# A graph network of four layers: the order of the front and a further set of identity products

## What was changed

`WARM` has a fifth entry of four. In TensorE's list the value products of group 0 stand ahead of its scores; identity products stand between queries, keys and values of group 0 and on both sides of the queries of group 1; the set ahead of the first transposes is gone from there. In VectorE's list the normalised rows of group 1 no longer stand behind the values of group 0. Farther back some pieces change places.

```diff
--- before.py
+++ after.py
@@ -19,7 +19,7 @@
 HID = 3
 IN_FLIGHT = 3
 
-WARM = [12, 4, 4, 4]
+WARM = [12, 4, 4, 4, 4]
 
 WHOLE = [0, 1]
 
@@ -71,8 +71,8 @@
         "load_w:12 load_w:13 store:0 store:1 store:2 store:3 ",
     "pool":
         "root1:0 x_plus_bo:0 root1:1 x_plus_bo:1 root1:2 x_plus_bo:2 probs0:0 probs1:0 root1:3 split_hi:4 split_hi:5 "
-        "probs0:1 probs1:1 root2:0 split_hi:6 x1_plus_b2:0 probs0:2 split_hi:7 split_hi:8 root2:1 probs1:2 split_hi:9 "
-        "split_hi:10 x1_plus_b2:1 root2:2 probs0:3 gate_biases:0 probs1:3 split_lo:10 root_0:0 x_plus_bo:3 affine_0:0 "
+        "probs0:1 probs1:1 root2:0 x1_plus_b2:0 split_hi:6 probs0:2 split_hi:7 root2:1 probs1:2 split_hi:8 split_hi:9 "
+        "split_hi:10 x1_plus_b2:1 root2:2 probs0:3 gate_biases:0 probs1:3 x_plus_bo:3 split_lo:10 root_0:0 affine_0:0 "
         "root2:3 root_0:1 split_hi:11 x1_plus_b2:2 x1_plus_b2:3 root_1:0 affine_0:1 split_lo:11 root_1:1 maskT:0 "
         "root_0:2 affine_1:1 affine_1:0 affine_0:2 root_2:0 split_hi:12 maskT:1 split_hi:13 root_0:3 root_2:1 "
         "split_hi:14 root_1:2 split_lo:12 affine_1:2 affine_0:3 split_lo:13 split_lo:14 root_1:3 affine_1:3 r_sigmoid:0 "
@@ -81,8 +81,8 @@
     "act":
         "nxT:0 edges:0 q:0 k:0 edges:1 nxT:1 exps0:0 q:1 k:1 exps1:0 split_hi:2 split_hi:3 nxT:2 split_hi:0 "
         "probT_act0:0 split_hi:1 probT_act1:0 exps0:1 att:0 exps1:1 q:2 k:2 probT_act0:1 probT_act1:1 exps0:2 att:1 "
-        "n2T:0 nxT:3 exps1:2 gelu0:0 gelu1:0 q:3 gelu2:0 probT_act0:2 k:3 gelu3:0 probT_act1:2 n2T:1 att:2 gelu0:1 "
-        "exps0:3 gelu1:1 xT_out_0:0 gelu2:1 gelu3:1 q_0:0 n2T:2 exps1:3 exps_0:0 xT_out_0:1 probT_act0:3 probT_0:0 "
+        "n2T:0 nxT:3 exps1:2 gelu0:0 q:3 k:3 probT_act0:2 gelu1:0 gelu2:0 gelu3:0 probT_act1:2 n2T:1 att:2 gelu0:1 "
+        "gelu1:1 exps0:3 gelu2:1 xT_out_0:0 gelu3:1 q_0:0 n2T:2 exps1:3 exps_0:0 probT_act0:3 xT_out_0:1 probT_0:0 "
         "gelu0:2 probT_act1:3 q_0:1 att:3 apply_0:0 exps_0:1 xT_out_1:0 probT_0:1 gelu1:2 q_1:0 gelu2:2 apply_0:1 "
         "gelu3:2 xT_out_1:1 n2T:3 exps_1:0 q_1:1 probT_1:0 xT_out_0:2 gelu0:3 exps_1:1 q_0:2 gelu1:3 apply_1:0 "
         "probT_1:1 gelu2:3 xT_out_2:0 gelu3:3 exps_0:2 probT_0:2 apply_1:1 q_2:0 xT_out_0:3 xT_out_2:1 apply_0:2 q_0:3 "
@@ -93,12 +93,12 @@
         "apply_2:3 Y_hi1:2 new_rows:0 hT:3 Y_hi2:2 Y_hi3:2 Y_hi0:3 Y_hi1:3 Y_hi2:3 Y_hi3:3 new_rows:1 oT:2 r_tanh:2 "
         "apply_3:0 apply_3:1 oT:3 z_tanh:2 n_tanh:2 r_tanh:3 z_tanh:3 n_tanh_a:3 n_tanh_b:3 ",
     "dve":
-        "stats1:0 apply1:0 edge_bias:0 stats1:1 v:0 apply1:1 peaks0:0 edge_bias:1 masks:0 stats1:2 peaks1:0 shares0:0 "
+        "stats1:0 apply1:0 edge_bias:0 stats1:1 apply1:1 peaks0:0 edge_bias:1 stats1:2 v:0 masks:0 peaks1:0 shares0:0 "
         "apply1:2 stats1:3 shares1:0 split_lo:2 split_lo:3 v:1 nx_split:2 probT_dve0:0 peaks0:1 probT_dve1:0 split_lo:0 "
-        "peaks1:1 split_lo:1 shares0:1 split_lo:4 shares1:1 x1:0 probT_dve0:1 apply1:3 peaks0:2 probT_dve1:1 apply2:0 "
-        "peaks1:2 split_lo:5 n2_split:0 nx_split:3 shares0:2 v:2 x1:1 split_lo:6 shares1:2 split_lo:7 hid_split0:0 "
-        "hid_split1:0 v:3 probT_dve0:2 masks:1 apply2:1 probT_dve1:2 hid_split2:0 n2_split:1 peaks0:3 hid_split3:0 "
-        "peaks1:3 x2:0 att_lo:2 hid_split0:1 split_lo:8 hid_split1:1 x1:2 xT_split_0:0 hid_split2:1 apply2:2 "
+        "peaks1:1 split_lo:1 shares0:1 split_lo:4 shares1:1 x1:0 probT_dve0:1 apply1:3 peaks0:2 apply2:0 probT_dve1:1 "
+        "peaks1:2 split_lo:5 n2_split:0 nx_split:3 shares0:2 v:2 x1:1 split_lo:6 split_lo:7 hid_split0:0 hid_split1:0 "
+        "shares1:2 probT_dve0:2 v:3 apply2:1 probT_dve1:2 masks:1 n2_split:1 hid_split2:0 peaks0:3 hid_split3:0 "
+        "hid_split0:1 att_lo:2 x2:0 peaks1:3 hid_split1:1 x1:2 split_lo:8 xT_split_0:0 hid_split2:1 apply2:2 "
         "hid_split3:1 shares0:3 n2_split:2 peaks_0:0 x2:1 y_0:0 shares1:3 probT_dve0:3 shares_0:0 split_lo:9 "
         "xT_split_0:1 probT_dve1:3 residual_0:0 att_lo:3 peaks_0:1 y_0:1 hid_split0:2 x1:3 xT_split_1:0 shares_0:1 "
         "residual_0:1 hid_split1:2 apply2:3 hid_split2:2 peaks_1:0 y_1:0 hid_split3:2 xT_split_1:1 n2_split:3 x2:2 "
@@ -115,12 +115,12 @@
         "gated_nh:3 result:2 n_before_tanh_a:3 kept:3 n_before_tanh_b:3 blend_a:3 blend_b:3 stats_3a:3 stats_3b:3 "
         "result:3 ",
     "pe":
-        "warm:0 warm:2 nx_turned:0 q:0 warm:1 k:0 scores:0 v:0 nx_turned:1 q:1 warm:3 k:1 fuse:0 nx_turned:2 fuse:1 v:1 "
-        "probs_turned0:0 scores:1 probs_turned1:0 attend:0 q:2 wo:0 k:2 probs_turned0:1 scores:2 probs_turned1:1 v:2 "
-        "attend:1 n2_turned:0 nx_turned:3 wo:1 up0:0 v:3 q:3 probs_turned0:2 up1:0 k:3 up2:0 down0:0 up3:0 "
-        "probs_turned1:2 scores:3 n2_turned:1 attend:2 down1:0 up0:1 down2:0 down3:0 up1:1 turned_0:0 wo:2 down0:1 "
-        "up2:1 down1:1 up3:1 q_0:0 n2_turned:2 down2:1 scores_0:0 down3:1 y_0:0 probs_turned0:3 turned_0:1 up0:2 "
-        "probs_turned_0:0 probs_turned1:3 attend_0:0 q_0:1 attend:3 y_0:1 scores_0:1 wo:3 turned_1:0 up1:2 "
+        "warm:0 nx_turned:0 q:0 warm:2 k:0 warm:1 v:0 scores:0 nx_turned:1 warm:3 q:1 warm:4 k:1 fuse:0 nx_turned:2 "
+        "fuse:1 v:1 probs_turned0:0 scores:1 probs_turned1:0 attend:0 q:2 wo:0 k:2 probs_turned0:1 scores:2 "
+        "probs_turned1:1 v:2 n2_turned:0 attend:1 nx_turned:3 wo:1 up0:0 q:3 k:3 probs_turned0:2 up1:0 v:3 up2:0 "
+        "down0:0 up3:0 probs_turned1:2 scores:3 n2_turned:1 down1:0 attend:2 up0:1 down2:0 up1:1 down3:0 wo:2 up2:1 "
+        "turned_0:0 down0:1 down1:1 up3:1 q_0:0 n2_turned:2 down2:1 scores_0:0 down3:1 y_0:0 probs_turned0:3 turned_0:1 "
+        "up0:2 probs_turned_0:0 probs_turned1:3 attend_0:0 q_0:1 attend:3 y_0:1 scores_0:1 wo:3 turned_1:0 up1:2 "
         "probs_turned_0:1 down0:2 attend_0:1 q_1:0 up2:2 y_1:0 scores_1:0 up3:2 down1:2 turned_1:1 n2_turned:3 down2:2 "
         "down3:2 q_1:1 probs_turned_1:0 turned_0:2 up0:3 scores_1:1 attend_1:0 q_0:2 up1:3 y_1:1 scores_0:2 y_0:2 "
         "probs_turned_1:1 up2:3 turned_2:0 attend_1:1 down0:3 up3:3 down1:3 down2:3 down3:3 probs_turned_0:2 q_2:0 "
```

## The computation

```python
# layer 0: encoder, 8 heads of 32
nx = ln(x) ; q, k, v = nx @ wq + bq, nx @ wk + bk, nx @ wv + bv
scores = q @ k.T / sqrt(32) + where(adj > 0, 0.1 * adj, -inf)      # per head
x1 = x + softmax(scores) @ v @ wo + bo
x  = x1 + gelu(ln(x1) @ w1 + b1) @ w2 + b2
# layers 1: twice   x = ln(x + masked_softmax(q k.T) @ x @ Wc.T)
# layer 2:          x = ln(x + masked_softmax(Q K.T) @ x Wv Wo + bo)
# layer 3: mean of neighbours per label (4 labels), linear, relu, GRU gates, layer norm
```

## Where the time went without the edit

| | before |
|---|---|
| median of 3 runs | 262.41 us (261.17 to 262.75) |
| the profiled execution: its time, its span | 259.84 us, 258.1 us |
| spans of cores 0 to 7 | 255.5, 257.9, 257.8, 256.6, 255.7, 258.1, 256.6, 256.4 us |
| TensorE / VectorE / ScalarE / GpSimd busy | 93% / 76% / 60% / 51% |

### Profiler output for the unedited kernel

One profiled execution on the slowest core, in us unless ns is written; L12 is line 12 of the kernel. 1 busy time (PEld: TensorE's weight loads), 2 busy tenths in 40 slices (PEclk: granted clock), 3 DMA queues, 4 the chain that ended last, 5 costly groups with the idle time before them and its releaser, 6 DMA issues.

```text
span 258.1 us, 5303 instructions; the slowest of 8 cores (255.5 to 258.1 us)
## 1 busy us (share of the span) xinstructions
PE 239.3 (93%) x1960; PEld 223.3 (87%) x1960; DVE 195.0 (76%) x559; ACT 153.7 (60%) x407; POOL 130.7 (51%) x160
## 2 busy tenths in 40 slices
PE   7767978989999999999999999999999999999971
PEld 7646857879999989999999999899999998899970
DVE  1239198989898787997699757969878765798585
ACT  1337689695667697857975577482453356444420
POOL 1213574739440368671281999877855360015521
PEclk9997999999999999999999999999999999999997
DMA  5887960000400000200000600000000000000211
GB/s 143 223 222 203 299 199 3 3 0 0 145 24 1 3 0 3 83 1 3 0 3 1 244 3 0 4 0 0 3 0 0 3 0 3 0 3 3 81 41 41
DMA packets 6889, 12.81 MB, mean 50 GB/s; under 512 B 592, under 2 KB 4688, under 8 KB 6736
## 3 DMA queue, kind: packets, MB, share of 16 engines
q1 hardware_dynamic: 6864, 12.48, 16.2%
HBM read 11.43 MB, written 1.05 MB: 48 GB/s over the span
## 4 chain that ended last, share of the span: by engine, by line
PE 67%; ACT 13%; DVE 10%; POOL 4%; issue 3%; DMA 1%; DVEq 0%; SPq 0%; POOLq 0%
PE bank L1173 15%; PE bank L1175 14%; PE bank L1174 14%; PE bank L1167 14%; ACT prob L660 6%; PE bank L1162 3%; PE bank L1280 2%; DMA cols<-in_cols 1%; DVE hid_lo L827 1%; PE bank L1263 1%; POOL maskT L576 1%; DVE prob L918 1%; ACT q L702 1%; ACT L682 1%; DVE stats L811 1%
## 5 line engine op out<-in xcount | busy, mean ns | idle before, releaser
L504 POOL TENSOR_SCALAR var<-mv 128x2 f32<-128x2 f32 x16 | 3.8, 236 | 54.3 <-DVE mv L815 48.4
L532 POOL TENSOR_TENSOR prob<-prob,share_e 128x1024 f32<-128x1024 f32 x8 | 16.4, 2053 | 17.8 <-DVE share_e L927 17.8
L660 ACT ACTIVATE prob<-prob,shift_e 128x128 f32<-128x128 f32 x64 | 24.8, 394 | 0.4 <-DVE shift_e L918 0.3
L682 ACT ACTIVATE hid_lo_full<-bank,cols 128x256 f32<-128x256 f32 x32 | 13.5, 472 | 14.4 <-PE bank L1175 14.3
L811 DVE BATCH_NORM_STATS2 stats<-X 128x6 f32<-128x256 f32 x44 | 16.5, 418 | 7.2 <-DMA cols<-in_cols 4.8
L729 ACT ACTIVATE X<-X,offset,rstd 128x256 f32<-128x256 f32 x28 | 15.3, 595 | 8.6 <-POOL offset L512 8.6
L1173 PE MATMUL bank<-xT_hi,w_lo 128*128 128x256 f32 x64 | 18.7, 293 | 0.1
L1173 PE MATMUL bank<-w_hi,hid_lo 128*128 128x256 f32 x64 | 18.7, 292 | 0.0
L1173 PE MATMUL bank<-n2T_hi,w_lo 128*128 128x256 f32 x64 | 18.6, 290 | 0.1
L1175 PE MATMUL bank<-w_hi,hid_hi 128*128 128x256 f32 x64 | 18.0, 281 | 0.0
L1174 PE MATMUL bank<-w_lo,hid_hi 128*128 128x256 f32 x64 | 18.0, 281 | 0.0
(11 more groups left out here) (182 smaller groups left out, 927.8 us busy)
## 6 DMA issues: line engine op xcount, KB each, us to landing
w_lo_full<-in_w SPq DMA_DIRECT2D x11, 512.0 KB, 5.3
first_raw<-in_w SPq DMA_DIRECT2D x2, 512.0 KB, 5.3
w_hi_full<-in_w SPq DMA_DIRECT2D x2, 512.0 KB, 7.3
rows<-in_rows SPq DMA_DIRECT2D x1, 1024.0 KB, 8.7
out_rows<-X SPq DMA_DIRECT2D x3, 256.0 KB, 2.2
X<-in_x SPq DMA_DIRECT2D x2, 256.0 KB, 4.4
X<-in_x SPq DMA_DIRECT2D x1, 512.0 KB, 7.4
adj_in<-in_adjT SPq DMA_DIRECT2D x1, 512.0 KB, 4.0
```

The costliest lines, as they stand in the source:

```text
L532: pool.tensor_tensor(p_, p_, share.unsqueeze(2).broadcast_to([P, HEADS, P]), ALU.mult).then_inc(ev["prob"], 1)
L660: last = act.activation(p_, p_, ACT.Exp, bias=shift[:, h:h + 1], scale=-1.0, accum_out=total[:, h:h + 1])
L682: last = act.activation(hid_of(g, p)[0][:, j, :], bank[6][:, j * TOK:(j + 1) * TOK], ACT.Gelu, bias=col("b1", 2 * p + j))
```

## A guess before measuring

TensorE (93% of the span) was taken as the bound, leaving only the front to gain: 1.4 + 1.2 + 0.5 - 0.3 = 2.8 us where the clock was lost, about 2.7 for the slowest core. Forecast 259.7 us, range 257.6 to 262.3.

## Timing with the edit

New time over old: 0.9916, so faster.

| | before | after |
|---|---|---|
| median of 11 runs each | 261.74 us (260.07 to 262.75) | 259.73 us (257.06 to 260.77) |
| ratio to before, 95% interval | | 0.9916 [0.9888, 0.9944] |
| the profiled execution: its time, its span | 259.84, 258.1 us | 258.90, 257.1 us |
| spans of cores 0 to 7 in it | 255.5, 257.9, 257.8, 256.6, 255.7, 258.1, 256.6, 256.4 | 254.1, 255.0, 255.1, 257.1, 254.4, 254.6, 255.5, 254.5 us |

What follows compares the result with a forecast made beforehand.

Steps and rivals of the forecast that it cites:

- The late rows hold up the second group: Front, VectorE: group 1's normalised rows no longer wait behind values 0, so TensorE turns group 1 1.4 us earlier.
- The clock is held in the queries of the second group: Queries of group 1: identity products cover the wait for ScalarE; clock held, queries save 1.2 us, products behind them about 0.5.
- The additional products cost about 0.3 us: Front, TensorE: the additional four identity products cost about 0.3 us net, as they move rather than all add.
- the prediction's two terms: Front: 1.4 us gained by rows no longer waiting for values 0, less about 0.3 us for the additional identity products.
- its sum for a core that kept its clock: Front, on cores keeping their clock before queries of group 1: a gain of 1.4 us.
- The strongest way to the other side: Before queries 0: TensorE idles, clock falls, about 3 us lost against 1.4 gained, 264.0 us; slower by over 1%: 0.09.
- The slowest core gains about 2.7 us: Whole span: the three cores that lost their clock had the longest spans, so the slowest should gain about 2.7 us.
- the 2.8 of the sum: Front, on a core that lost its clock: 1.4 + 1.2 + 0.5 - 0.3 = 2.8 us gained.
- The reshuffles farther back are neutral: Behind the front: the pieces that change places there were taken as neutral, neither gaining nor costing time.

## Looking back

### Why the prediction was right in sum and off in several of its terms

The main cause of the gain is the order of the front, not the identity products. With the value products of the first group ahead of its scores on TensorE, the normalised rows of the second group ahead of the first group's values on VectorE, and the identity products left in their old places, the kernel took 257.5 us against 261.2 before (ratio 0.987); the changed kernel took 259.7 against 261.7 (0.992). With the identity products and their places alone it took 260.1 against 261.2 (0.997, interval up to 1.0005).

*The late rows hold up the second group: right, but the term was too small.* The prediction gave 1.4 us for rows that no longer wait for the values of the first group. The order alone brings the second group's transposes 2.75 us nearer to the first's (11.90 to 9.15 us). The sum had missed that TensorE waited a second time, 0.93 us ahead of the scores for the keys to be read out by ScalarE; value products put there fill that wait. With only the rows moved on VectorE the distance is 10.26 us, 1.64 less, near the predicted term; with only the value products moved on TensorE it is 9.54 us, 2.36 less. Each alone gave 257.6 to 257.8 us against 261.7 before.

*The clock is held in the queries of the second group: right, but it needed only one of two parts.* Before, three cores of eight ran them at 3.04 to 3.16 us; after, all run them at 1.97. The prediction put this to the identity products that cover the wait. They do suffice: with them alone, the rows as late as before, all eight cores ran these queries at 1.96 to 1.97 us. But so does the order alone, with no identity product in that place. TensorE was busy 1.37 to 1.88 of the four microseconds from 17 to 21 us before, 2.26 to 2.57 with the products alone and 2.79 to 3.35 with the order alone. Busy windows of the kernel before, core 0 (clock kept) and core 5 (clock lost from about 22 us on; stretch, its length, busy us and instructions of PE, PEld, DVE, ACT, POOL, granted clock, DMA share, GB/s):

```profile
17.00:21.00 4.00, 1.38 (x8) 0.75 (x7) 3.57 (x20) 1.90 (x6) 1.27 (x1) 1.00 0.92 247
...
17.00:21.00 4.00, 1.88 (x10) 1.16 (x8) 2.74 (x18) 0.65 (x2) 1.27 (x1) 1.00 0.73 207
```

The Trainium skill, "TensorE: Matmul & The Clock Gate", section "What's actually happening", says that the lower clock is the state of rest and that activity releases it. The trace agrees between kernels, where more work in the gap went with a kept clock. It does not say which core of one kernel loses it: the three that did were busy 1.57 to 1.88 us in those four, the five that did not 1.37 to 1.42.

*The additional products cost about 0.3 us: too little.* The set between the keys and the values of the first group lies on the path, since with the new order no wait is left there for it to fill. It costs 0.95 us (core 0: second group's transposes 10.10 us after the first's with it, 9.15 without). With the old order the same place was a wait, and the set cost nothing (11.84 us with it, 11.90 without). The set ahead of the queries of the second group lies in a wait too: 1.86 us from transposes to queries with and without it. The front thus gained 1.80 us by the order and this set, where the prediction's two terms give 1.1; its sum for a core that kept its clock, 1.4, had left the 0.3 out.

*The strongest way to the other side: it happened, on part of the cores.* The prediction gave the loss of the clock in the queries of the first group, after the set ahead of the first transposes had gone, about 3 us against 1.4 gained. In the trace it came on one core of eight: 3.08 us for the queries where the others took 1.97, 1.66 us in all by the transposes of the third group (19.77 against 18.11), and 257.1 us at the end, the slowest. It cost about half of the 3 us, since on this core the keys already ran at 1.89 us again. Because the time is that of the slowest of eight cores, a loss on one is enough. With four more products in the very first set no core of the trace lost its clock; the median core stayed (255.0 and 254.8 us), and the kernel took 257.0 us, a ratio of 0.985 against the 0.992 of the change. The changed kernel itself took 257.06 and 257.49 us in the two of its eleven executions whose slowest core stayed under 256 us.

*The slowest core gains about 2.7 us: too much by a quarter.* The kernel gained 2.0 us. Against a core that had lost its clock in the queries of the second group, the third group's transposes came 3.5 us nearer to the first's (21.58 to 18.11), more than the 2.8 of the sum; the clock lost in the queries of the first group took up to 1.66 us of it back. That the forecast of 259.7 us met 259.73 is in part luck: a larger gain was paid back by a loss that the sum did not hold, and the sum was taken from a median of 262.41 us over three runs, where the eleven runs gave 261.74.

*The reshuffles farther back are neutral: not contradicted, and not shown.* Both parts of the front without them gave 0.9898 [0.9843, 0.9954], the whole change 0.9916 [0.9888, 0.9944]. From the transposes of the third group to the end core 0 took 228.7 and 228.8 us, the median core 229.3 and 229.6, against 228.9 before.

*What else is on the slowest core.* Core 3 has a stall farther back, which neither the prediction nor an experiment isolates. Timeline of the kernel after, core 3:

```profile
73.08 1.04 POOL L590 CAST w_hi<-w_lo_full 128x1024 fp32r<-128x1024 f32 x1 [6.85 <-DMA w_lo_full<-in_w]
73.13 1.28 DVE L825 CAST hid_hi<-hid_lo_full 128x512 fp32r<-128x512 f32 x1
74.09 1.45 POOL L537 TENSOR_TENSOR X<-X,rows 128x512 f32<-128x512 f32 x1
74.44 1.65 DVE L827 TENSOR_TENSOR hid_lo<-hid_lo_full,hid_hi 128x512 fp32r<-128x512 f32 x1
...
76.14 0.39 PE L1173 MATMUL bank<-w_hi,hid_lo 128*128 128x256 f32 x1 [1.04 <-DVE hid_lo L827]
```

The same pieces on core 0, where GpSimd starts when the split is nearly done:

```profile
72.40 0.42 DVE L825 CAST hid_hi<-hid_lo_full 128x512 fp32r<-128x512 f32 x1
72.85 0.69 DVE L827 TENSOR_TENSOR hid_lo<-hid_lo_full,hid_hi 128x512 fp32r<-128x512 f32 x1
73.22 1.24 POOL L590 CAST w_hi<-w_lo_full 128x1024 fp32r<-128x1024 f32 x1 [8.77 <-DMA w_lo_full<-in_w]
```

Where GpSimd's cast and addition run beside them, the two instructions of VectorE's split take 2.93 us (1.28 + 1.65) in place of 1.11 (0.42 + 0.69), and TensorE waits 1.04 us. The Trainium skill, "SBUF — State Buffer", section "Who interferes with whom", says that VectorE's casts in a two-port mode, and its instructions with two inputs in SBUF, contend with GpSimd's reads; the trace agrees. Four cores of the changed kernel have TensorE wait 1.0 to 1.3 us in this stretch (busy 18.7 to 19.0 of 20 us between 60 and 80 us), on three of them for the split that follows the slow one. In the kernel before three cores wait there, for 0.5 to 0.8 us. Each variant has such a wait on some core, so the reshuffles farther back are not needed for it; whether they make it more frequent, and what decides on which core the two meet, was not tried and stays open.

### What to carry to other kernels

Where a group starts late, look for the piece that it waits behind on its own engine, not only for what that piece waits for: here a bias addition that nobody needed yet held the next group, and moving it, or what it waited for, each gave 1.5%. Identity products are free only inside a wait; once the order has closed the wait, the same products lie on the path (0.95 us), and moving them out of an earlier place can put the low clock there. With eight cores and a time set by the slowest, compare the spans of all cores: four products more in the first set left the median core nearly alone and were worth 0.7% by the ratios.

### What the runs showed of the hardware

Short gaps were enough to lose the clock, and only on some cores. Ahead of the queries of the first group, core 3 of the changed kernel had idle gaps of 0.48 and 1.20 us and was busy 1.50 of the 3 us from 6 to 9 us; the queries then took 3.08 us, at a granted clock of 0.61 from 9 to 13 us, mostly 1.2 GHz. Core 7 of the same execution idled longer and kept 2.4 GHz: its gaps were 1.38 and 1.20 us, it was busy 0.66 of the same 3 us, and its queries took 1.97 us.

```profile
7.32 0.66 PE L1162 MATMUL bank<-ident,nx 128*128 128x128 f32 x4 [1.38 <-DVE nx L821]
9.18 1.97 PE L1167 MATMUL bank<-xT_full,first_raw 128*128 128x256 f32 x8 [1.20 <-ACT xT_full L621]
```

So the gaps alone do not tell which core will lose it. The page of the Trainium skill "TensorE: Matmul & The Clock Gate", section "What's actually happening", says that the point where the clock changes differs from run to run of the same kernel; the trace agrees, between cores with one and the same program.
